# Four orders instead of one: each engine interleaves the steps of three threads in an order of its own

## The diff under test

ORDER becomes four strings, one for each engine, of 456 digits each as before. A new function, holders, walks through an order and lists, for every bank or buffer that steps hold, which step takes it after which; the lists of the four orders have to be equal. So two engines may take steps of different threads in a different sequence, but whatever is passed on is passed on in one sequence. TensorE's order is another than the common one before, too. The instructions of each step are the same, on the same engine, with the same waits on semaphores. Only the code that reads the common order and the four calls of weave change.

```diff
-ORDER = ("22220220202202022202220202222022220020202022020022210011011011011011011010101000",
...
+ORDER = {"tensor": ("22020220222222002220220000200222202222200200220220020000200000020111001001010011",
...
+         "vector": ("22220220220022222002022220222200220000220220022200002022100010001010100111100011",
...
+         "scalar": ("22220202222200222202002022202202000022202020220200200202002010001101001000110111",
...
+         "gpsimd": ("20222002200020002022020220002002022222222200000022222222020020101101000100101010",
...
-        threads, done = [thread, thread, heads_steps], [0, 0, 0]
-        order = [int(c) for row in ORDER for c in row]
-        for s in order:
...
-        def weave(later, heads):
+        def holders(order):
+
+            threads, done, held = [thread, thread, heads_steps], [0, 0, 0], {}
+            for s in order:
+                after = {0: done[2] > 0, 1: done[2] == len(heads_steps), 2: True}
+                assert after[s]
+                for o in range(len(threads)):
+                    k = done[o]
+                    if o != s and 0 < k < len(threads[o]):
+                        assert not set(threads[o][k - 1]) & set(threads[o][k]) & set(threads[s][done[s]])
+                for thing in threads[s][done[s]]:
+                    held.setdefault(thing, []).append((s, done[s]))
+                done[s] += 1
+            assert done == [len(t) for t in threads]
+            return held
+
+        orders = {engine: [int(c) for row in rows for c in row] for engine, rows in ORDER.items()}
+        assert all(holders(order) == holders(orders["tensor"]) for order in orders.values())
+
+        def weave(engine, later, heads):
 
             threads = [later(s) for s in range(STREAMS)] + [heads()]
-            for s in order:
+            for s in orders[engine]:
                 next(threads[s])
             assert all(next(t, None) is None for t in threads)
...
-                weave(woven, heads)
+                weave("gpsimd", woven, heads)
...
-                weave(later, heads)
+                weave("tensor", later, heads)
...
-                weave(later, heads)
+                weave("scalar", later, heads)
...
-                weave(later, heads)
+                weave("vector", later, heads)
```

More of the change, by code:

```diff
@@ L110 @@
 QUERY_UNIT = 16.0
-ORDER = ("22220220202202022202220202222022220020202022020022210011011011011011011010101000",
[L115 to L119, removed]
+ORDER = {"tensor": ("22020220222222002220220000200222202222200200220220020000200000020111001001010011",
+            "00101101111111110101000001010000111111010111101110100111011101111111111000110000",
+            "11101100101011101101100111000000001000001000000000000100000011011111110111101111",
+            "01111111101111101100100100000111100011101101111010101100000000000000000100000001",
+            "10100000011010111111111111110111111101111111110000000001001000010000100010111011",
+            "11111011111110001011010101010100110100101011010110111111"),
+         "vector": ("22220220220022222002022220222200220000220220022200002022100010001010100111100011",
+            "11111011010001100000100100000101000110111011111111111011111111111001001110100001",
+            "01111000100101111011100000010000100100000010001000010001100000011011111101110001",
+            "10111111111111111011100001010110000011110110110111100100100000010000000000011000",
+            "00010010000111111101111011111111011111011111011001000010001100001000001001011111",
+            "10101111111111100100100100111100010011001010101011111111"),
+         "scalar": ("22220202222200222202002022202202000022202020220200200202002010001101001000110111",
+            "11111001001010110010100111000000110110100111011111111101111100011010111110000110",
+            "11100101111101010101010000110000000011000000000100001101100100110100111111111111",
+            "01010111101010100111100010100000111110111110011000001000000000100101000001011001",
+            "10100000111010001111111111110111111111110010011011001000001001000000101101100111",
+            "11010111111111100101000011100010011100101001101011111111"),
+         "gpsimd": ("20222002200020002022020220002002022222222200000022222222020020101101000100101010",
+            "11101001000101000111011100000001011101111111001111010111110110101101101101010111",
+            "11101101110110000110001111010001100110001000101000000101001000001001010111100001",
+            "11101001010011101001110011111011111010100011100110010110100000100011100001100000",
+            "10010001000111001111011111111011110110011000010010100000011110111010011101111111",
+            "10111110011110010011100110110110101101100011100101010011")}
```

## What the kernel has to compute

```python
h = relu(layernorm(x)); x = x + L0(h, adj)    # 8-head masked attention, relu, @ Wo
h = relu(layernorm(x)); x = x + L1(h, adj)    # three rank-1 attention blocks, each with a feed-forward part
h = relu(layernorm(x)); x = x + L2(h, adj)    # bilinear attention, elu
h = relu(layernorm(x)); x = x + L3(h, adj)    # rank-1 attention, elu

def L1(x, adj):                               # x is 512 x 256 for each graph
    for l in range(3):
        scores = leaky_relu(x @ a_i + (x @ a_j).T + b)
        x = layernorm(x + softmax(where(mask, scores, -inf)) @ x)
        x = layernorm(x + gelu(x @ W1[l] + b1[l]) @ W2[l] + b2[l])
    return x
```

## Where the time went without the edit

| | us |
|---|---|
| time, median of 3 | 437.13 (436.53 to 437.58) |
| span of the profiled execution, slowest core | 435.8 |
| other cores of that execution | 433.4 to 434.4 |
| TensorE busy (matmul) | 376.1, 86% of the span |
| VectorE busy | 313.1, 72% |
| ScalarE busy | 248.7, 57% |
| GpSimd busy | 109.2, 25% |

### One profiled run, no edit

The page is one execution under the profiler, slowest core; times in us unless marked ns, Lnnn a source line. Parts: engine busy times, 40 slices in busy tenths (PEclk is TensorE's granted clock), DMA queues, the critical chain, the costliest instruction groups (busy, mean ns, idle before and its releaser), DMA issues. The chain is left out here.

```text
span 435.8 us, 7701 instructions; the slowest of 8 cores (433.4 to 435.8 us)
## 1 busy us (share of the span) xinstructions
PE 376.1 (86%) x2674; PEld 241.6 (55%) x2674; DVE 313.1 (72%) x911; ACT 248.7 (57%) x452; POOL 109.2 (25%) x144
## 2 busy tenths in 40 slices
PE   6889998999799189999759999949999998989775
PEld 5433242264237066756647675738766675757664
DVE  5898764726536958487798767699647659879777
ACT  2415446544873383555857554767745535765785
POOL 4330330415200154360415452033120202021100
PEclk9989999999999769999989999997999999999899
DMA  8368879494000035000031200000000000000002
GB/s 218 120 137 219 257 144 236 53 150 138 2 2 2 0 49 146 0 2 2 0 97 12 40 0 2 0 2 0 3 2 0 2 2 1 2 0 2 3 0 98
DMA packets 22662, 23.35 MB, mean 54 GB/s; under 512 B 7120, under 2 KB 18528, under 8 KB 22368
## 3 DMA queue, kind: packets, MB, share of 16 engines
q1 hardware_dynamic: 18288, 19.57, 16.7%
q0 software_dynamic: 4208, 3.28, 5.5%
q10 hardware_dynamic: 128, 0.02, 0.0%
HBM read 22.96 MB, written 3.15 MB: 60 GB/s over the span
## 5 line engine op out<-in xcount | busy, mean ns | idle before, releaser
L1717 DVE TENSOR_TENSOR arena<-g_full,arena 128x512 f16<-128x512 f32 x48 | 33.2, 697 | 46.7 <-ACT g_full L1395 30.4
L1395 ACT ACTIVATE arena<-U,b_col 128x512 f16<-128x512 f32 x48 | 32.9, 686 | 48.3 <-PE U L442 40.5
L423 POOL TENSOR_TENSOR rstd<-ve,minus_half 128x4 f32<-128x4 f32 x20 | 20.9, 1046 | 156.6 <-DVE mean_neg L562 156.5
L1256 ACT ACTIVATE arena<-U 128x512 f32<-128x512 f32 x64 | 35.9, 595 | 31.8 <-PE U L835 31.8
L440 PE MATMUL Y<-weights_hi,arena 128*128 128x256 f16 x192 | 52.4, 273 | 1.8 <-DVE arena L1717 1.8
L442 PE MATMUL Y<-weights_hi,arena 128*128 128x256 f16 x192 | 52.4, 273 | 0.0
L441 PE MATMUL Y<-weights_lo,arena 128*128 128x256 f16 x192 | 52.4, 273 | 0.0
L440 PE MATMUL G<-arena 128*128 128x256 f16 x160 | 45.0, 281 | 2.8 <-DVE arena L1762 1.7
L441 PE MATMUL G<-arena 128*128 128x256 f16 x160 | 44.8, 280 | 0.0
L442 PE MATMUL G<-arena 128*128 128x256 f16 x160 | 44.7, 279 | 0.0
L440 PE MATMUL U<-hT_hi,weights_hi 128*128 128x512 f16 x112 | 43.2, 386 | 0.7 <-DVE hT_lo L1485 0.3
(11 more groups left out here) (272 smaller groups left out, 916.6 us busy)
## 6 DMA issues: line engine op xcount, KB each, us to landing
arena<-in_L_gnn_W SPq DMA_DIRECT2D x5, 1024.0 KB, 6.9
weights_hi<-in_L_gnn_W POOLq DMA_DIRECT2D x6, 512.0 KB, 8.2
qk_parts<-arena SPq DMA_DIRECT2D x8, 256.0 KB, 6.2
arena<-qk_parts SPq DMA_DIRECT2D x12, 128.0 KB, 3.4
x<-in_x SPq DMA_DIRECT2D x2, 512.0 KB, 7.5
z<-in_adj SPq DMA_DIRECT2D x1, 1024.0 KB, 9.9
probs<-in_adj SPq DMA_DIRECT2D x1, 1024.0 KB, 5.0
mask_self<-in_L_gnn_W SPq DMA_DIRECT2D x1, 1024.0 KB, 13.6
```

Of the source, the lines that this page charges most:

```text
L423: nc.gpsimd.tensor_tensor(rstd[:, s, :], ve[:, s, :], minus_half[:, :], ALU.pow)\
L1256: nc.scalar.activation(PT[:, i % (2 * HG), :], U[i % 2][:, :], ACT.Exp, scale=SCALE)\
L1395: nc.scalar.activation(dst, U[c % 2][:, :], ACT.Gelu, bias=b1_col[:, l, c:c + 1]).then_inc(g_ready[s], 1)
L1717: v.tensor_tensor(GL[:, c % RING, :], G32[:, c % 2, :], GH[:, c % RING, :], ALU.subtract)\
```

## Forecast, written ahead of the run

TensorE's pace bounds the kernel, leaving its idle time, about 60 us, and lost clock. 10 us of waits removed plus 1 us of clock, less 4 us returning, leaves 7: 437 - 7 = 430 us, 8 in 10 between 421 and 438.

## Measured

The edit cost 0.99% of the run time.

The kernel became slower: 441.08 us (440.72 to 441.64) against 436.83 us (435.91 to 437.58, now four runs) for the kernel before, a ratio of 1.0099 with a 95% interval of 1.0082 to 1.0116.

The account below looks back on a forecast made before the run.

Parts of the forecast that it names:

- TensorE sets the pace, and what can be won is its idle time and the clock lost by it: Whole kernel: TensorE busy 376.1 of 435.8 us; only about 60 us idle and clock lost after idle stretches can be won.
- The waits at the attention hand-offs, 29.8 us, fall by a third, 10 us: TensorE's waits for VectorE's lines 1664, 1636 and 1578, 29.8 us together; a third taken as removed, 10 us.
- The case that was named: 150.35 to 151.95 us: VectorE does the other thread's line 1675 and statistics between masked-maxima halves; TensorE has nothing ready.
- About 4 us come back as waits elsewhere: Some 4 us of the gain return as other waits, since VectorE is busy 33.32 of 44 us from 132 to 176 us.
- An order of VectorE's own can put such a step behind the urgent one: At attention hand-offs, VectorE's own order can put the other thread's line 1675 and statistics behind urgent masked maxima; no separate size.
- About 1 us of the clock returns: Perhaps 1 us returned of what TensorE's clock loses after idle stretches.
- the stretch that was named: From 132 to 176 us, TensorE was busy 31.78 of 44 us at a granted clock of 0.84.
- A lead is worth its size at the end: Not stated in the prediction; its sum carries removed waits, less those that come back, straight to the 430 us.
- GpSimd's own order brings almost nothing: GpSimd waits 156.5 us for one line, so its own order brings almost nothing.
- The strongest way to the other side, 440 us: An early queued step waits for a late producer, blocking ready work: few 3 us waits, 440 us; slower had chance 0.18.
- its second term: One more stretch at a lowered clock, added to a few 3 us waits to give 440 us.

## Looking back

### Why the prediction was wrong

The main cause: from 250 to 310 us VectorE's own new order puts a block of one stream (norm multiply, four dots, the halves, 3.6 to 4.2 us) ahead of a subtraction of the other stream for which TensorE and ScalarE already wait. With VectorE alone back in the common order over that stretch the kernel took 437.65 us, level with before (ratio 1.0001, 0.9991 to 1.0011); with all of the new orders it took 441.08 us (ratio 1.0099). With TensorE alone back it took 441.04 us, and with ScalarE and GpSimd back 441.53 us. Swapping two pairs of neighbouring digits in VectorE's string gave back 3.62 of the 4.15 us that its whole stretch gave by the traces up to 310 us, but only about half by time: 439.01 us (ratio 1.0044).

- **TensorE sets the pace, and what can be won is its idle time and the clock lost by it.** The runs bear this out: from 255 to 310 us, where the lead was lost, its idle time grew from 7.3 to 12.1 us (mean of the eight cores). Over the whole kernel the idle time that was won early came back later (57.3 us before, 57.7 us after), and the difference that is left is busy time, 376.9 against 380.3 us for the same matmuls.
- **The waits at the attention hand-offs, 29.8 us, fall by a third, 10 us.** Right in kind and near in size: on the slowest cores they fell to 18.2 us, by 11.6 us, and as a mean of the eight cores from 28.6 to 17.3 us, by 11.2 us. The case that was named, masked maxima broken by the other stream's statistics, went with it: the wait for the masked maxima fell from 8.2 to 2.7 us. Which engine's order won this was not tested; the new orders up to 250 us were tested only as a whole.
- **About 4 us come back as waits elsewhere.** This is the step that failed. It was taken from VectorE's load in one stretch, 33.32 of 44 us, and not from the places where its queue would hold urgent work. All of it came back, some 11.6 us: as means of the eight cores, TensorE's waits at the hand-offs shrank by 11.2 us and its idle time as a whole grew by 0.4 us. As such means, the waits for the feed-forward subtraction went from 1.1 to 4.8 us, those for the low half of the turned norm (line 1510, before 1485) from 0.6 to 4.0 us, and those for ScalarE's norm from 1.1 to 3.9 us; a single wait of 5.36 us stood at a transposed tile where, on the same core, two of 1.8 and 3.3 us had been. On the whole the kernel was 3.26 us ahead at 255 us and 2.96 us behind at 310 us. In these traces VectorE does its steps in the order of its string, so a step of 4 us put early holds up all behind it by up to 4 us. The Trainium skill, "PSUM — Partial Sum Buffer", section "Engine vs sequencer instructions", calls the queues of ScalarE, VectorE and GpSimd strict first in, first out; the trace agrees, with the subtraction's input ready at 260.67 us and the subtraction at 264.31 us.
- **"An order of VectorE's own can put such a step behind the urgent one."** It can, but the strings were taken as if they did so everywhere. The same kind of step was moved the wrong way in two places. Both could be read from the strings: VectorE's order has the last step of stream 0's second feed-forward ahead of the second step of stream 1's, and the last step of stream 1's second feed-forward ahead of the second step in which stream 0's third attention turns its scores; the common order had both pairs the other way round.
- **About 1 us of the clock returns.** This term had the wrong sign on the whole. It came in the stretch that was named, 0.84 to 0.92 from 132 to 176 us on the slowest cores. But over the kernel TensorE's busy time at the lower level, a granted clock of 0.50, went from 25.0 to 29.6 us (mean of the eight cores), while the mean granted clock stayed (0.957 and 0.959). At that level the matmuls of 128x256 start 0.21 us apart and not 0.11, so half of the added 4.6 us, about 2.3 of the 3.4 us of longer busy time, is the clock's; this is an estimate from these figures, and the rest of the 3.4 us is not explained. On core 3 the clock was at 0.50 for 3.4 us from 266 us, right behind an idle time of 1.99 us, and for 6.8 us from 290 us, beginning inside the one of 5.36 us; in the kernel before, it was at 0.50 for 3.4 us from 286 us and 3.4 us from 293 us.
- **A lead is worth its size at the end.** This was taken without saying so, and it failed too. With the new orders up to 250 us and the old one behind, the kernel was 3.02 us ahead at 255 us and 1.24 us at 261 us, and took 435.34 us (ratio 0.995), 2.4 us less than before. In the new orders VectorE's small casts of the next weights fall beside GpSimd's weight subtractions, and took 0.50 to 0.60 us where they had taken 0.16; TensorE then waits 1.8 to 1.9 us that it didn't wait before, on every core of every kernel that has the new orders up to 250 us. That this overlap is what ate the 1.8 us is read from the traces and wasn't tested by a run of its own.
- **GpSimd's own order brings almost nothing.** No run contradicts it, and none tested it alone.
- **The strongest way to the other side, 440 us**, was the one that came: a step put early blocks ready work behind it. It was put at 0.18. The forecast named a producer that is late; at the two places above the producer was in time, and the early step was merely long. So 440 us is near the measured time partly by luck: its second term, one more stretch at a lowered clock, didn't come (37.2 us at the lower level before, 36.1 us after, as means of the cores); more work fell into such stretches instead.

As a balance by the traces: 3.26 us won up to 255 us; 6.22 us lost to 310 us, of which VectorE's order 4.15 us and 2.07 us that remain with its old order, of which the overlap with GpSimd at 255 us is some 1.9 us; 0.9 us lost in the last 40 us. That gives 3.9 us of the 4.25 measured. Where in the last 40 us the 0.9 us go wasn't isolated. Six kernels, this one and five of the experiments, have the same new orders in that part and lose 0.1 to 1.8 us in it, so the orders there don't fix the size alone; the one with the old order in that part gains 0.2 us.

### What to carry to other kernels

When each engine gets an order of its own, the freedom is also one to put a long step ahead of an urgent short one; before trusting a new order, look for the short operations that empty a bank or a buffer and see what stands right ahead of them in each queue. A wait that is removed early in a kernel is a lead and not a gain: compare the starts of the same operations along the whole span, and see where the lead is lost. The mean granted clock can stay while more of the work falls into its low stretches, so ask how much TensorE is busy there. Orders that share one sequence of holders can be spliced, which makes "which engine, which stretch" a question of four runs.

### What the runs showed that was not expected

- ScalarE loads its function table nine times in the new orders and seven times before, since its order now goes from gelu to exp and back around 162 to 171 us. One load on core 3 of after:

```profile
162.64 1.28 ACT L1386 ACT_TABLE_LOAD   x1
163.93 0.72 ACT L1386 ACTIVATE probs<-probs,less_top 128x512 f32<-128x512 f32 x1
```

  The two loads are 2.6 us of ScalarE's time, and the new orders are still 3.26 us ahead behind them. The Trainium skill, "ScalarE: Activation LUTs", section "What ACT_TABLE_LOAD costs", gives about 1283 ns for the load, which this trace agrees with (1.28 us), and about 1380 ns more for a drain; here the next operation starts 1.29 us behind the start of the load, and the one before it had ended at 162.62 us, so the load is all that it costs.
- Between 310 and 397 us all seven kernels keep their distance from before to within 0.03 us. TensorE is busy 82.3 of 86.9 us there at a granted clock of 1.00, in each of them. This stretch passed a lead or a delay on unchanged; it neither healed nor added.
- VectorE's sum, cast and subtraction on 128x4 elements cost 0.16 to 0.17 us each with GpSimd at rest and 0.50 to 0.60 us beside its subtractions.
